# A decoder on one core: TensorE's products of constants at the start of the cross attention stages, moved in part into the statistics blocks

## The edit

`token_stats` gets a parameter `warm`: so many products of the same two constants on TensorE, into a PSUM tile of their own, beside the statistics. Stage 2 has one there and two instead of four at the start of its attention block; the one behind each of the first two units stays. Stage 5 has two there and one instead of four at the start of its attention block.

```diff
-def token_stats(core, mv, rstd, tag, rms_eps=None, factor=None, prefetch=None, beside=None, x_in=None, const_in=None):
+def token_stats(core, mv, rstd, tag, rms_eps=None, factor=None, prefetch=None, beside=None, x_in=None, const_in=None, warm=0):
...
+        warm_ps = room.ps("warm_ps", [P, 512]) if warm else None
         block = ctx.enter_context(nc.Block())
...
+        if warm:
+            @block.tensor
+            def _(pe):
+                for _ in range(warm):
+                    nc.tensor.matmul(warm_ps[:, :], core.c("ident"), core.c("age"), start=True, stop=True)
...
-        token_stats(core, mv, rstd, "s2n", prefetch=load_context, beside=ones_column)
+        token_stats(core, mv, rstd, "s2n", prefetch=load_context, beside=ones_column, warm=1)
...
-                run_steps(pe, U, [(keep_busy(4, 0), 2), (scores, 3), (keep_busy(1, 1), 3), (weigh(0), 5), (turn(0), 4), (weigh(1), 5), (turn(1), 4),
+                run_steps(pe, U, [(keep_busy(2, 0), 2), (scores, 3), (keep_busy(1, 1), 3), (weigh(0), 5), (turn(0), 4), (weigh(1), 5), (turn(1), 4),
                                   (turn_x, 2)], unroll=2, head=U + 5)
...
         def keep_busy():
             ident, age = core.c("ident"), core.c("age")
-            for _ in range(4):
+            for _ in range(1):
                 nc.tensor.matmul(s_ps[:, 0, :], ident, age, start=True, stop=True)
...
-        token_stats(core, mv, rstd, "s5n", "eps_rms5", factor, prefetch=load_early)
+        token_stats(core, mv, rstd, "s5n", "eps_rms5", factor, prefetch=load_early, warm=2)
```

## The computation

```python
x = x + _L0_attn_ref(_layernorm(x), ...)             # stage 1
x = x + _L0_xattn_ref(_layernorm(x), ctx, ctx)       # stage 2, first half
x = x + _L0_ffn_ref(_layernorm(x), ...)              # stage 2, second half
x = x + _L1_attn_ref(_layernorm(x), ...)             # stage 4
x = x + _L1_xattn_ref(_layernorm(x), ctx, ctx, ...)  # stage 5, first half
x = x + _L1_ffn_ref(_layernorm(x), ...)              # stage 5, second half

# L0_xattn: 32 query heads of 8, 8 kv heads
scores = jnp.einsum('bkgsd,bktd->bkgst', qh, kh) / scale
out = jnp.einsum('bkgst,bktd->bkgsd', jax.nn.softmax(scores, axis=-1), vh)
# L1_xattn: 16 query heads of 16, 4 kv heads, rms norm and rope of q and k, causal
scores = jnp.einsum('bgnqd,bgkd->bgnqk', qg, k) * scale
out = jnp.einsum('bgnqk,bgkd->bgnqd', softmax(where(causal, scores, -1e30)), v)
return out @ w_out.T
```

## Baseline

| | |
|---|---|
| median of 3 runs | 1765.09 us (1760.82 to 1766.98) |
| profiled execution, its own time | 1766.67 us |
| its span | 1764.9 us |
| mean granted TensorE clock | 0.963 of full speed |
| PE (TensorE matmul) busy | 1597.0 us, 90% |
| DVE (VectorE), ACT (ScalarE), POOL (GpSimd) busy | 62%, 49%, 38% |

### Its profile

The page is one execution under the profiler, slowest core; times in us unless marked ns, Lnnn a source line. Parts: engine busy times, 40 slices in busy tenths (PEclk is TensorE's granted clock), DMA queues, the critical chain, the costliest instruction groups (busy, mean ns, idle before and its releaser), DMA issues. The chain is left out here.

```text
span 1764.9 us, 37020 instructions
## 1 busy us (share of the span) xinstructions
PE 1597.0 (90%) x14668; PEld 1288.6 (73%) x14668; DVE 1088.4 (62%) x1734; ACT 863.5 (49%) x1466; POOL 672.9 (38%) x527
## 2 busy tenths in 40 slices
PE   6999999999996887799999797999996898999998
PEld 4888888888885665687788564666664675888887
DVE  5777677676776887576332477999995565111111
ACT  3555555455453565555422346676672674222222
POOL 0121211211213562431422255999995430323232
PEclk9999999999998997899999798999998997999999
DMA  3011111111112200000102020000000900000000
GB/s 104 16 63 55 40 62 60 34 61 60 51 44 101 85 2 26 7 11 11 40 1 105 21 65 7 1 2 1 2 1 19 359 22 1 1 13 6 8 12 12
DMA packets 72351, 70.26 MB, mean 40 GB/s; under 512 B 24816, under 2 KB 64368, under 8 KB 71840
## 3 DMA queue, kind: packets, MB, share of 16 engines
q1 hardware_dynamic: 72224, 68.46, 12.1%
HBM read 46.03 MB, written 19.27 MB: 37 GB/s over the span
## 5 line engine op out<-in xcount | busy, mean ns | idle before, releaser
L655 POOL TENSOR_TENSOR s_w_parts<-s_w_raw,s_w_parts 128x768 fp32r<-128x768 f32 x15 | 27.8, 1854 | 402.9 <-ACT s_w_parts L605 402.9
L1477 DVE TENSOR_TENSOR s6f_hid<-s6f_act_sb,s6f_u_ps 128x512 f32<-128x512 f32 x64 | 44.0, 688 | 219.3 <-PE s6f_u_ps L1428 219.3
L1500 POOL TENSOR_TENSOR s6f_hid_parts<-s6f_hid,s6f_hid_parts 128x512 fp32r<-128x512 f32 x64 | 82.8, 1294 | 225.8 <-ACT s6f_hid_parts L1466 225.8
L2216 POOL TENSOR_TENSOR s4b_with_q<-s4b_with_q 128x1024 f32<-128x1024 f32 x64 | 150.8, 2376 | 0.9 <-DVE s4b_with_q L2171 0.9
L2171 DVE TENSOR_TENSOR s4b_with_q<-s4b_c_ps,s_q_rows 128x2048 f32<-128x2048 f32 x64 | 146.0, 2284 | 2.2 <-PE s4b_c_ps L2310 2.2
L588 PE MATMUL s_o_ps<-s_w_parts,s_zT 128*128 128x256 f32 x768 | 110.8, 295 | 4.1 <-DVE x_rows L691 4.1
L529 PE MATMUL s_v_ps<-s_wv_parts,s_xnT 128*128 128x256 f32 x768 | 104.9, 287 | 8.2 <-ACT s_v L634 6.8
L1466 ACT ACTIVATE s6f_hid_parts<-s6f_hid 128x512 fp32r<-128x512 f32 x64 | 40.5, 632 | 145.0 <-PE s6f_o_ps L1448 140.8
L529 PEld LDWEIGHTS s_v_ps<-s_wv_parts,s_xnT 128*128 128x128 f32 x768 | 97.3, 191 | 13.8 <-ACT s_v L634 10.0
L1448 PEld LDWEIGHTS s6f_o_ps<-s6w_parts,s6f_hid_parts 128*128 128x128 f32 x768 | 99.1, 188 | 6.6 <-issue 1.0
L588 PEld LDWEIGHTS s_o_ps<-s_w_parts,s_zT 128*128 128x128 f32 x768 | 97.5, 193 | 8.8 <-issue 4.5
(11 more groups left out here) (329 smaller groups left out, 4003.8 us busy)
## 6 DMA issues: line engine op xcount, KB each, us to landing
stored_weights<-s1q_halves SPq DMA_DIRECT2D x16, 768.0 KB, 3.7
s6w_parts<-stored_weights SPq DMA_DIRECT2D x32, 384.0 KB, 7.6
s1q_packed<-in_codes SPq DMA_DIRECT2D x8, 384.0 KB, 4.4
s1q_scale<-in_scale_rows SPq DMA_DIRECT2D x8, 384.0 KB, 4.9
s3p_raw<-in_ffn_pieces SPq DMA_DIRECT2D x8, 384.0 KB, 8.7
early_values<-s_vbd SPq DMA_DIRECT2D x1, 2176.0 KB, 12.3
s_vbd<-early_values SPq DMA_DIRECT2D x4, 544.0 KB, 7.5
x_rows<-in_x SPq DMA_DIRECT2D x4, 512.0 KB, 5.6
```

The lines of the kernel that those rows point to most:

```text
L655: nc.gpsimd.tensor_tensor(w_parts[:, slot, 1, :, :], w_raw[:, slot, :, :], w_parts[:, slot, 0, :, :], ALU.subtract).then_inc(w_low, 1)
L1477: nc.vector.tensor_tensor(hid[:, f % 2, :], act_sb[:, f % 2, :], u_ps[:, f % 2, :], ALU.mult) \
L1500: nc.gpsimd.tensor_tensor(hid_parts[:, f % 2, 1, :], hid[:, f % 2, :], hid_parts[:, f % 2, 0, :], ALU.subtract).then_inc(low_done, 1)
L2216: nc.gpsimd.tensor_tensor(with_q[:, half, :, 0, :, n_, :], with_q[:, half, :, 0, :, n_, :], with_q[:, half, :, 1, :, 1 - n_, :], op).then_ ...
```

## On the chip

The edit hardly moved the run time (-0.14%).

| | before | after |
|---|---|---|
| median of 20 runs | 1764.7 us (1760.82 to 1766.98) | 1762.3 us (1757.44 to 1764.64) |
| profiled execution, its own time | 1766.67 us | 1760.59 us |
| its span | 1764.9 us | 1758.8 us |
| mean granted TensorE clock | 0.963 | 0.967 |

The ratio of the times is 0.9986, 95% interval 0.9979 to 0.9992: 2.4 us faster, 0.14%. The two profiled executions are 6.1 us apart: the one before took 1766.67 us, near the upper end of its 20 runs, and the one after 1760.59 us, the fifth shortest of its 20. A part of the 6.1 us is therefore not the change's.

What follows compares the result with a forecast made beforehand. The prediction took TensorE's own queue to be last ready at both pipeline starts. Gains of 2.1 us (stage 2) and 1.7 us (stage 5), less 0.8 us for the clock, gave 3.0 us: 1762.0 us, range 1758.0 to 1766.0.

Steps and rivals of the forecast that it cites:

- Stage 2's term: Start of stage 2: two products fewer let the scores begin between 569.7 and 570.3; gain 2.1 us, at most 2.6.
- Stage 5's start: Start of stage 5: the wait for the output weights, landed at 1371.6, opens the pipeline; gain about 1.7 us, not 5.
- The clock's term: Stage 5, ahead of the weights: TensorE idles about 3 us; 0.8 us taken back for a longer or earlier low-clock stretch.
- The products beside the statistics: Inside the statistics blocks: they cost nothing, ending before or with VectorE's and ScalarE's chain there.
- The slower case that was feared: First tiles of both stages: clock left at 0.50, each pipeline turn 1 to 2 us longer; 1767 us; chance 0.05.

## Looking back

### Why the time came out close to the forecast: stage 2 as foreseen, stage 5's gain lost in full

The change moved TensorE's products of constants (multiplications whose results nobody reads) from the start of two attention blocks in part into the statistics blocks ahead of them, with fewer in all. The forecast was 1762.0 us; measured were 1762.3 against 1764.7 us, a ratio of 0.9986 (0.9979 to 0.9992). Below, times in a stage are counted from the start of its statistics block, ScalarE's table load.

**Main cause.** The measured gain of 2.4 us (by the interval of the ratio 1.4 to 3.7 us) is stage 2's earlier start. With two products instead of four ahead of the first transposes, the first scores begin 6.5 to 6.6 us after the block's start in four kernels, against 9.0 and 8.4 us in two kernels with four products: 2.1 us in the mean. These last two run the same code up to there and differ by 0.6 us, so one pair of profiles gives this gain to about half a microsecond. Stage 5 gives about nothing: the first exponent comes 16.1 to 16.3 us after the block's start in three kernels with one product, and 16.1 us in two with four at the same place and none beside the statistics. With stage 5's part of the change alone the kernel took 1763.24 us against 1763.96, ratio 0.9997 (0.9988 to 1.0006). With stage 2's part alone it took 1762.13 us, ratio 0.9992 (0.9983 to 1.0001). These two times alone would not separate the parts, as both intervals reach 1; the split rests on the landmarks in the traces and on the kernel with four products, below.

**Stage 2's term.** The forecast took 2.1 us, and a bound of 2.6 us by the other operand of the scores, GpSimd's spread keys. Both hold: the profiled pair shows 2.5 us. The scores of the kernel after wait for the spread keys (idle 0.97 us until GpSimd), which end at 569.85, and begin at 569.99. In two of the other three kernels with two products the copy of the transposes came last, by 0.1 us or less.

**Stage 5's start.** The forecast said that the wait for the output weights would open the pipeline, 6.5 us after their transfer is issued, and that three products fewer are therefore worth 1.7 us and not 5. Right: TensorE idled 2.91 us until the weights, and the first transposes began 1.9 us earlier (7.87 us after the block's start instead of 9.80).

**The clock's term: the step that was mis-sized.** The forecast took 0.8 us back for a longer or earlier stretch at the lower clock. It was 1.9 us, the whole gain of stage 5's earlier start. After its one product TensorE idled, the granted clock fell from 1.00 to 0.50 during the wait and stayed at 0.50 (the level of 1.2 GHz) past the first exponent. From the first transposes to the first exponent the kernel took 8.20 us at 0.50, against 6.28 us at 0.96 before. In two other kernels with one product there the clock was at 0.50 before that product began (it took 2.07 us instead of 1.12), and the stretch took 8.20 us as well. The sum can be followed along the chain, with the kernel that has four products in stage 5 as the one at 1.00:

- first transposes to ScalarE's copy of them: 1.16 us (1365.74 to 1366.90) against 0.69 (1366.20 to 1366.89), 0.47 more;
- mask products and scores, to the second tile's transposes: 2.21 us (1368.16 to 1370.37) against 1.26 (1368.15 to 1369.41), 0.95 more;
- those transposes to their copy: 1.15 us (1370.37 to 1371.52) against 0.69 (1369.41 to 1370.10), 0.46 more. Behind the second tile's copies stand ScalarE's table load and the exponent, which is why these transposes count too.

Together 1.9 us. The forecast named one step, the scores (1.16 instead of 0.69 us, which is 0.47 us), and took 0.8 us; there are three steps in a row on this chain, and the middle one holds the mask products besides the scores.

**How much of the closeness is luck.** Stage 5 was to give 0.9 us (1.7 less 0.8) and gave none. The gain came out 0.6 us smaller than the 3.0 us that were forecast. The forecast counted from 1765.09 us, the median of three runs, which lies 0.4 us above the median of 20. The two errors partly cancel, and so the time came out 0.3 us from the forecast.

**Shown by taking the cause away.** With four products instead of one at the start of stage 5, TensorE was busy until 0.21 us before the weights released it, the clock was 1.00, the same stretch took 6.33 us and the first exponent came 14.09 us after the block's start instead of 16.07. That kernel took 1759.45 us, ratio 0.9974 (0.9965 to 0.9983) to the kernel before: 4.6 us, nearly twice the change's gain, with the first transposes at about the same point (7.76 us against 7.87).

**The products beside the statistics.** The forecast said that they cost nothing. In stage 5 that holds: the attention block's products begin 3.84 us after the block's start with them and 3.85 without. In stage 2 they begin 0.17 us later (2.38 us instead of 2.21), which the first scores do not show. In the kernel after they bring nothing either. With the same counts in the attention blocks and none beside the statistics the kernel took 1761.73 us, ratio 0.9989 (0.9980 to 0.9998), the same as the change within the intervals. But two such products decide what four products behind them are worth in stage 5. With none beside the statistics the clock fell to 0.50 while TensorE idled there, the four products took 6.1 us, and the first exponent came 16.08 us after the block's start. With two, the clock stayed at 1.00, the four took 3.70 us, and it came at 14.09 us. The two kernels, both with stage 2's part of the change, differ in nothing else, and took 1762.13 and 1759.45 us.

**The slower case that was feared**, a clock of 0.50 through the first tiles of both stages with 2 us lost beyond the gain (1767 us), came true in half. Stage 5 ran its first tile at 0.50, and lost its gain but no more. Stage 2 did not: its two products ran straight into the transposes, and the clock was 0.57 on average in the microsecond from 567, and 1.00 from 568 on.

**What released the clock.** The Trainium skill, page "TensorE: Matmul & The Clock Gate", section "What's actually happening", says that "the default state is throttled, and activity releases the throttle". This trace agrees, with a delay: 0.50 through stage 2's products of the kernel before from 565.53, 0.81 in the microsecond from 570, then 1.00. Its section "HAM oscillation — how this bites in real kernels" describes bursts of matmuls parted by waits for transfers, in which the next burst starts at the lower clock. The 2.91 us wait for the weights, with 0.56 on average inside it and 0.50 behind it, is such a case in the kernel after.

**What the two profiled executions hide.** They differ by 6.1 us, the medians by 2.4. Of the 6.1, 2.5 are stage 2's start. Another 2.1 are the end of stage 2, which the change doesn't touch: from the last transposes of its input to the first ones of the part behind it, the profiled execution of the kernel before took 19.7 us at a clock of 0.50 from 687 on, and the other five kernels of this study took 17.6. One of these five has the same code up to there as the kernel before (it has stage 5's part of the change alone), so the 2.1 us are a difference between executions and not the change. A further 1.5 us lie between there and stage 5; they were not taken apart.

### What to carry to other kernels

A product of constants that nobody reads earns its place by what TensorE would do without it. So first find the operand that TensorE really waits for (here a transfer that lands 6.4 to 6.7 us after its issue). Cut the row where TensorE itself is last (2.1 us in stage 2), and let it last until the operand comes where TensorE would idle (three products more in stage 5: 1759.45 us instead of about 1762). How long a row lasts depends on the clock at its start: four products took 3.70 us at 1.00 and 6.1 us from 0.50, and it was two products in the idle block ahead that made the difference. When pricing a clock of 0.50, count each TensorE step on the chain to the first result and not the one that comes to mind.

### What the runs showed of the hardware that was not expected

- Once the clock was at 0.50 at the start of stage 5, the first tile did not bring it back, though TensorE was busy 5.21 of the 8.20 us behind the weights: in the kernel after it rose only in the microsecond from 1376, with TensorE busy without a pause since 1373.17. All three kernels with a single product there showed the same 8.20 us, and in the other two the clock rose in the microsecond from 1378.
- Products beside the statistics did not always find the clock up. In stage 2 of the kernel after it was 0.50 from TensorE's last work of the stage before, through 3.4 us of idle time, and past the product (2.05 us). In stage 5 two such products took 1.96 us in one kernel (clock 1.00) and 2.92 us in another with the same code there.
- Code that no kernel changed differed by 2.1 us between executions (17.6 and 19.7 us at the end of stage 2), with a granted clock of 0.84 and 0.50 in most of it. A single pair of profiles can therefore not be subtracted to find an effect of 2 us; landmarks close to the change do better (0.6 us apart in two executions of the same code at the start of stage 2).
